# Who watches the landing of the gathers in the first edge sweep of a graph network

### What is the reference?

```
h = relu(layernorm(x))
# layer 0: GATv2 attention, 4 heads of 64
m     = leaky_relu((h @ W_l + b_l)[src] + (h @ W_r + b_r)[dst] + edge_attr @ W_e, 0.2)
alpha = softmax over the edges of each dst of einsum('ehf,hf->eh', m, att)
out   = segment_sum((h @ W_l + b_l)[src] * alpha, dst).mean(heads) + bias
x     = x + relu(batchnorm(out))
# layer 1: mean aggregation
h = relu(layernorm(x))
x = x + segment_mean(h[src], dst) @ w_l.T + h @ w_r.T + b
```

### What does the change do?

SyncE waits for the landing of a quad of gathers ahead of the edge loads of the slot quad with the same number, raises `landed`, and gives GpSimd a token (`told`) for each four quads; GpSimd takes a token per sixteen gathers, of which four stand ready at the start, and brings down the quads' semaphores (`g1`) itself. The loop of SyncE is cut in two, 24 whole turns and 2 written out, and the 16 semaphores are those that the third sweep uses as well. Register values that a wait goes by pass through a maximum with one, on ScalarE and on TensorE in the first and third sweep.

```diff
--- before.py
+++ after.py
@@ -135,6 +135,11 @@
             if self.n:
                 self.eng.wait_ge(self.s, self.n).then_inc(self.s, -self.n)
             self.n, self.eng = 0, None
+
+    def at_least_one(eng, out, value, top):
+
+        eng.reg_alu(out, value, 1, ALU.max)
+        return eng.snap(out, min_val=1, max_val=top)
 
     def take1(eng, sem):
         eng.wait_ge(sem, 1).then_inc(sem, -1)
@@ -491,12 +496,16 @@
         return [Flow(f"{name}{i}") for i in range(n)]
 
     NQ = G // 4
-    hs, landed = sems("hs", 16), nc.alloc_semaphore("landed")
+    g1, landed = sems("g1", 16), nc.alloc_semaphore("landed")
+    assert [q.num for q in g1] == list(range(g1[0].num, g1[0].num + 16))
+    for k in (0, 8):
+        Q.inc_swdge_sem(g1[k:k + 8], [64] * 8, mode="add")
     es, st, mr, mb, mf = flows("es", 8), flows("st", 8), flows("mr", 4), flows("mb", 2), flows("mf", 2)
-    gf, t_rdy, zo_rdy, oh_rdy, m_rdy, free1, wt_rdy, fin, hf, hc = flows("p1_", 10)
+    gf, t_rdy, zo_rdy, oh_rdy, m_rdy, free1, wt_rdy, fin, hf, hc, go, told = flows("p1_", 12)
 
 
     S.sem_inc(hf.s, 6)
+    S.sem_inc(told.s, 4)
     for q in st:
         S.sem_inc(q.s, 16)
     S.sem_inc(mf[1].s, 1)
@@ -561,10 +570,18 @@
     close(mb[0])
     def load_edges():
 
-        with S.Fori(0, NS // 64) as i:
+        def some(i, quads):
             et = Table(S, tabD[1:2, :], i, "e", NT * 128 - 128, 64)
             for j in range(64):
                 half = j // 16
+                if j % 4 == 0 and j // 4 < quads:
+                    q = j // 4
+                    if q % 4 == 0:
+                        take1(S, go.s)
+                    S.wait_ge(g1[q], 64)
+                    S.sem_inc(landed, 1)
+                    if q % 4 == 3:
+                        S.sem_inc(told.s, 1)
                 if j % 16 == 8:
                     mf[(half + 1) % 2].take(S)
                     load_rel_turned(ds(i * 4 + half + 1, 1), (half + 1) % 2)
@@ -574,21 +591,29 @@
                 S.dma_start(zring[:, j % 32, 1, :], ea[ds(et(j), 128), :]).then_inc(es[(j // 4) % 8].s, 16)
             close(*st, *mf)
 
+        whole_loops = NG3 // 64
+        with S.Fori(0, whole_loops) as i:
+            some(i, 16)
+        for i in range(whole_loops, NS // 64):
+            some(i, max(0, NG3 // 4 - 16 * i))
+
     def gather_sources():
 
         for t in range(NG3):
             q = t // 4
             if t == 256:
                 dAI.wait(Q)
+            if t % 16 == 0:
+                told.take(Q)
+                n = min(4, NG3 // 4 - q)
+                Q.inc_swdge_sem(g1[q % 16:q % 16 + n], [64] * n, mode="sub")
+                Q.sem_inc(go.s, 1)
             if t % 4 == 0:
                 hf.take(Q)
             at_src = first_src[:, t:t + 1] if t < 256 else more_src[:, t - 256:t - 255]
             Q.indirect_dma_start(HT[:, (t % G) * F:(t % G) * F + F], None, hD, bass.IndirectOffsetOnAxis(at_src, 0)
-                                 ).then_inc(hs[q % 16], 16)
-            if t % 8 == 7 or t == NG3 - 1:
-                for done in range(q - t % 8 // 4, q + 1):
-                    Q.wait_ge(hs[done % 16], 64 * (done // 16 + 1)).then_inc(landed, 1)
-        close(hf)
+                                 ).then_inc(g1[q % 16], 16)
+        close(hf, told)
 
     def score_products():
 
@@ -626,7 +651,7 @@
 
     def keep_turned():
 
-        needs = [A.alloc_register(f"na{q}") for q in range(16)]
+        needs, need = [A.alloc_register(f"na{q}") for q in range(16)], A.alloc_register("nd")
         offs = [A.alloc_register(f"ha{j}") for j in range(16)]
 
         def source_row(reg, slot):
@@ -646,7 +671,7 @@
                         A.load(offs[0:n], ringD[0:1, ds(i * 64 + 4 * q + 16, n)])
                     if p % 2 == 0:
                         gf.take(A)
-                        A.wait_ge(landed, A.snap(needs[q], min_val=1, max_val=NG3 // 4))
+                        A.wait_ge(landed, at_least_one(A, need, needs[q], NG3 // 4))
                     for k in (2 * (p % 2), 2 * (p % 2) + 1):
                         ins = source_row(offs[4 * (q % 4) + k], 4 * q + 4 + k)
                         if k == 0:
@@ -1211,10 +1236,6 @@
     sa.wait(V)
     W3 = lmS.rearrange("p (w t) f -> p w t f", t=2)
     sg.on(Q.memset(lmS, 0.0))
-    g1 = sems("g1", 16)
-    assert [q.num for q in g1] == list(range(g1[0].num, g1[0].num + 16))
-    for k in (0, 8):
-        Q.inc_swdge_sem(g1[k:k + 8], [64] * 8, mode="add")
     gf, o3_rdy, go3, oh_free, seen = flows("p3_", 5)
     i3 = flows("i3_", 4)
     landed3, flushed, placed = (nc.alloc_semaphore(n) for n in ("landed3", "flushed", "placed"))
@@ -1541,7 +1562,7 @@
             some(RING)
         some(NG3 % RING)
 
-    gate = [P.alloc_register(f"gt{q}") for q in range(16)]
+    gate, passed = [P.alloc_register(f"gt{q}") for q in range(16)], P.alloc_register("gp")
     SUMP = PS.rearrange("p k c -> p (k c)")
 
     def sums3():
@@ -1553,12 +1574,12 @@
             P.load(gate[8:16], spill_at[0:1, ds(i * 8, 8)])
             for j in range(64):
                 if j % 8 == 0:
-                    P.wait_ge(flushed, P.snap(gate[8 + j // 8], min_val=1, max_val=50 - BANKS))
+                    P.wait_ge(flushed, at_least_one(P, passed, gate[8 + j // 8], 50 - BANKS))
                 rows, sums = ahead(P, ring3[:, ds(row(j), 192)]), ahead(P, SUMP[:, ds(to(j), 192)])
                 if j % 4 == 0:
                     o3_rdy.take(P)
                 if j % 8 == 0:
-                    P.wait_ge(landed3, P.snap(gate[j // 8], min_val=1, max_val=NG3 // 4))
+                    P.wait_ge(landed3, at_least_one(P, passed, gate[j // 8], NG3 // 4))
                 ins = P.matmul(sums, oh3[:, (j // 4) % ONES, j % 4, :], rows, start=False, stop=False,
                                skip_group_check=True)
                 if j % 4 == 0:
@@ -1579,7 +1600,7 @@
                                 ).then_inc(o3_rdy.s, 1)
             close(oh_free)
 
-    ends_r = [A.alloc_register(f"en{g}") for g in range(16)]
+    ends_r, ended = [A.alloc_register(f"en{g}") for g in range(16)], A.alloc_register("ed")
     dO = dsem()
     outv = out.rearrange("(b p) f -> p b f", p=128)
 
@@ -1587,7 +1608,7 @@
 
         if g % 16 == 0:
             A.load(ends_r, ends_i[0:1, g:g + 16])
-        A.wait_ge(placed, A.snap(ends_r[g % 16], min_val=1, max_val=NS // 4))
+        A.wait_ge(placed, at_least_one(A, ended, ends_r[g % 16], NS // 4))
         for u in range(2):
             b = 2 * g + u
             ins = A.activation(SUMS[:, b, :, :].rearrange("p t f -> p (t f)"), PS[:, g % BANKS, u * 192:u * 192 + 192],
```

### Where does the old version spend its time?

The page is one execution under the profiler, slowest core; times in us unless marked ns, Lnnn a source line. Parts: engine busy times, 40 slices in busy tenths (PEclk is TensorE's granted clock), DMA queues, the critical chain, the costliest instruction groups (busy, mean ns, idle before and its releaser), DMA issues. The chain is left out here.

```text
span 5954.0 us, 73916 instructions
## 1 busy us (share of the span) xinstructions
PE 3650.6 (61%) x15077; PEld 2428.4 (41%) x15078; DVE 3069.5 (52%) x6656; ACT 1484.3 (25%) x6132; POOL 3619.3 (61%) x3589
## 2 busy tenths in 40 slices
PE   5888887777778787749999999832112222221222
PEld 3666666666666666524444445621000000000000
DVE  7655555555555555589999999861111111111112
ACT  2222222222222222256666664520000000000000
POOL 3666666666666666525555554017777777777777
PEclk9998989999999999969999999865555555555555
DMA  7443434333333333323333333141111111111112
GB/s 122 122 118 109 116 110 114 110 113 111 111 113 111 113 112 111 108 89 112 109 111 109 111 110 87 29 69 39 40 40 40 40 40 40 40 40 40 40 40 59
DMA packets 618643, 505.61 MB, mean 85 GB/s; under 512 B 433544, under 2 KB 446882, under 8 KB 618183
## 3 DMA queue, kind: packets, MB, share of 16 engines
q1 hardware_dynamic: 431914, 254.52, 16.0%
q0 software_dynamic: 101184, 130.04, 9.8%
q10 hardware_dynamic: 85341, 118.99, 5.9%
HBM read 374.02 MB, written 128.35 MB: 84 GB/s over the span
## 5 line engine op out<-in xcount | busy, mean ns | idle before, releaser
L1535 POOL DMA_INDIRECT BR<-g2D,mS x1564 | 1479.2, 946 | 703.3 <-issue 694.4
L586 POOL DMA_INDIRECT BR<-hD,AL x1308 | 1245.4, 952 | 767.5 <-issue 328.9
L1562 PE MATMUL PS<-BR,ZR 128*128 x1664 | 389.5, 339 | 1551.4 <-SPq L1512 1515.6
L616 PE MATMUL PS<-Wz,BR 128*128 128x264 f32 x3328 | 1116.2, 419 | 129.4 <-issue 91.5
L679 DVE SCALAR_TENSOR_TENSOR PS<-PS,a 128x528 f32<-128x528 f32 x832 | 596.0, 716 | 1098.3 <-PE PS L617 1084.7
L1577 DVE TENSOR_TENSOR ZR<-PS,ZR 128x512 bf16<-128x512 f32 x416 | 286.9, 691 | 1610.7 <-PE PS L1562 1610.3
L617 PE MATMUL PS<-BR 128*128 x3328 | 1084.7, 410 | 0.0
L940 PE MATMUL PS<-BR,ZR 128*128 128x329 f32 x3328 | 1028.5, 469 | 26.9 <-POOL BR L926 20.9
L1562 PEld LDWEIGHTS PS<-BR,ZR 128*128 128x128 bf16 x1664 | 173.1, 104 | 1767.8 <-SPq L1512 1563.2
L926 POOL TENSOR_TENSOR BR<-ZR,BR 128x768 f32<-128x768 f32 x416 | 615.5, 1480 | 417.7 <-ACT BR L912 415.8
L954 DVE TENSOR_TENSOR BR<-BR,PS 128x329 f32 x1664 | 813.5, 489 | 20.3 <-PE PS L940 13.7
(11 more groups left out here) (280 smaller groups left out, 2327.5 us busy)
## 6 DMA issues: line engine op xcount, KB each, us to landing
zD<-ZR ACTq DMA_DIRECT2D x416, 256.0 KB, 2.1
ZR<-zD SPq DMA_DIRECT2D x416, 256.0 KB, 2.6
BR<-relD SPq DMA_DIRECT2D x105, 512.0 KB
ZR<-ea SPq DMA_DIRECT2D x1664, 32.0 KB
BR<-g2D,mS POOLq DMA_INDIRECT x1564, 2.4
BR<-hD,AL POOLq DMA_INDIRECT x1308
AL<-hD SPq DMA_DIRECT2D x28, 224.0 KB, 2.6
BR<-hD,lmS POOLq DMA_INDIRECT x256
```

Source lines behind the costliest of these rows:

```text
L586: Q.indirect_dma_start(HT[:, (t % G) * F:(t % G) * F + F], None, hD, bass.IndirectOffsetOnAxis(at_src, 0)).then_inc(hs[q % 16], 16)
L616: P.matmul(m, zo1[:, p % 2, (j % 2) * 128:(j % 2) * 128 + 128], Wz, start=True, stop=False)
L1535: Q.indirect_dma_start(ring3[:, j * 192:j * 192 + 192], None, g2D, bass.IndirectOffsetOnAxis(mS[:, (j // 16) % 4, j % 16:j % 16 + 1], 0)). ...
L1562: ins = P.matmul(sums, oh3[:, (j // 4) % ONES, j % 4, :], rows, start=False, stop=False, skip_group_check=True)
```

### What were the times without the change?

| what | value |
|---|---|
| time, median of 3 (range) | 5947.4 us (5946.83 to 5950.52) |
| span of the profiled execution | 5954.0 us |
| TensorE matmul busy | 3650.6 us (61%) |
| VectorE busy | 3069.5 us (52%) |
| ScalarE busy | 1484.3 us (25%) |
| GpSimd busy | 3619.3 us (61%) |
| gathers of the first sweep (L586), first and last start | 82.8 and 2505.7 us |

### What did the forecast say?

The prediction took GpSimd's gathers to set the first sweep's pace: 438 us gained there less 95 us given back behind the last gather is 343 us, giving 5605 us, range 5550 to 5700 us.

### Faster or slower?

The edit saved 5.2% of the run time.

The changed kernel takes 5637.3 us (median of 4 runs, 5635.76 to 5640.02) against 5947.1 us: ratio 0.948, 95% interval 0.9465 to 0.9492, 310 us less.

A forecast was written before the change was run, and what follows sets the result against it.

The forecast's parts named there:

- GpSimd sets the pace of the first sweep: First sweep: without the watch, gathers every 1.26 us instead of 1.54, 0.28 us on each of 1564, 438 us in all.
- How the stops were read: First sweep, 1000 to 2400 us: GpSimd stands after every eighth gather until the quads land, 193 stops of 1.6 us.
- The cost of tying slots to gathers: End of first sweep: about 100 slots and two quads left after the last gather, about 110 us against 15 before.
- TensorE, SyncE and ScalarE can follow: First sweep: TensorE needs 1.0 us a slot, SyncE 0.75 us an edge load; ScalarE's added instruction is off the path.
- The maximum with one: Clamps on wait registers: one ScalarE register instruction per quad, off the path.
- The later sweeps stay: Second and third edge sweeps: no change expected.
- The way to slower: First sweep: edge loads start only after landings; 2 us per sixteen slots not hidden, about 6155 us; slower given 0.04.

### Why was the prediction right, and which of its terms were off?

The main cause of the 310 us: GpSimd issued eight gathers and then stood still until the newest of them had landed; the change takes that standstill away. The idle time ahead of every eighth gather was 2.47 us in the mean before and is 0.30 us after, and the last gather of the first sweep starts 426.9 us earlier; 107.6 us of this are given back behind it. It is shown both ways. With the wait for the newest two quads put back into the changed kernel, all else kept, the time was 6136.0 us, and the gathers slowed from 1.26 to about 1.6 us each. With the watch left on GpSimd but turned to the pair of quads (groups of four gathers) before the newest, the time was 5536.0 us, and its waits for landings shrank to the 0.30 us that lie between any two gathers. So it is the standstill, not the engine that watches and not the notice by quads.

What the Trainium skill says of this, in the page "DMA: Bandwidth & Descriptors", section "Rules for kernel authors": to overlap a DMA with compute, issue it early and wait on its semaphore late. The runs agree: 1.54 us a gather before and about 1.6 with the wait put back, 1.26 with it one pair later or on another engine. Its section "Anatomy of one DMA — SWDGE (gpsimd) path" puts the fixed part of a DMA issued by GpSimd at about 2.0 us. In the run with the standstill put back a gather took 2.2 us at the least and 2.4 us in the median from issue to landing, a little over that.

Point by point:

- GpSimd sets the pace of the first sweep, and would go at the third sweep's 1.26 us once the watch is gone: right, 317 gathers in 400 us are 1.26 us each. The term was 438 us, and the last gather starts 426.9 us earlier. GpSimd's idle time between the gathers fell by as much as was forecast, from 935.1 to 496.5 us or by 438.6 us (the wait ahead of the first gather left out). The 11 us that are missing lie elsewhere: the gathers themselves took 8.6 us more (1497.5 us busy against 1488.8), and the first one starts 3.1 us later (85.9 against 82.8 us).
- How the stops were read: the place was right, count and length were not. The prediction had 193 stops of 1.6 us between 1000 and 2400 us, but the 106 waits "until a landing" among them hold many of the ordinary 0.30 us between two gathers. In that stretch 114 eighths start, with 2.45 us ahead of each. The sum of the forecast went by the pace and not by this count, so the slip cost nothing.
- The cost of tying slots to gathers: the mechanism was right, the size too small, and this is the term that was furthest off for its size. A tile whose edges belong to two blocks of destinations is worked on in two slots, so 1564 gathers feed 1664 slots. SyncE now goes on to a quad of slots only when the quad of gathers with the same number has landed, so the surplus of slots is left for the end. The prediction had about 110 us behind the last gather where about 15 were before, 95 us given back. It is 126.0 us against 18.4, or 107.6 us given back. The number of slots was near (about 112 by the matmul records, 100 and two quads foreseen). But they took 1.13 us each (127 us over 112), with TensorE busy for 1.03 us of that, where two slots side by side in the timeline had given 1.0 us. That the tie is the cause is shown: with SyncE's 391 waits for landings spread evenly over its 416 quads of slots the rest shrank to 30.9 us, and the kernel took 5543.9 us.
- TensorE, SyncE and ScalarE can follow: right. TensorE was 87% busy (346.34 of 400 us) and did wait for edge loads, but GpSimd went on. With the watches spread it went at 1.19 us a slot and held that too.
- The maximum with one that a register passes through before a wait goes by it costs nothing: right, alone it gave 1.0002 of the time (0.9993 to 1.0012).
- The later sweeps stay: right, from the last score sum to the end it is 3429.9 us before and 3431.3 us after.
- The way to slower, edge loads that lose their lead: it exists, as TensorE waited 82.0 us in 900 us for edge loads, where the kernel before has no such row. It was hidden under GpSimd's pace, and the gathers didn't pay for it. The price that the prediction set on it, 208 us and about 6155 us in all, was added to the kernel before, as if nothing were gained on the gathers. Added to its own forecast it would have given 5813 us, still faster than before.

The sum of the prediction was 438 us gained less 95 us given back, 343 us; the sweep became 319.3 us shorter. Of the difference, 11 us lie in the gathers and 13 us in what is left behind them. Both errors go the same way, so neither hid the other. The profiled spans differ by 317.9 us, the medians by 310 us, as the profiled execution of the kernel before was 7 us longer than its median and that of the changed kernel 1 us shorter. So 5637.3 us stand against the 5605 us forecast.

Taken together, by the starts of the last gather and of the last score sum in the profiles:

| kernel | last gather, us | last score sum, us | between, us | time, us |
|---|---|---|---|---|
| before | 2505.7 | 2524.1 | 18.4 | 5947.1 |
| before with the maximum with one (the clamps) alone | 2501.9 | 2521.2 | 19.3 | 5951.8 |
| changed | 2078.8 | 2204.8 | 126.0 | 5637.3 |
| changed, standstill put back | 2579.1 | 2709.6 | 130.5 | 6136.0 |
| changed, 391 watches over 416 quads | 2083.3 | 2114.2 | 30.9 | 5543.9 |
| before with the clamps, GpSimd watches one pair later | 2090.7 | 2107.7 | 17.0 | 5536.0 |

### What carries over to other kernels?

An engine that issues transfers and watches them should not wait for its newest one while it has more to issue: here that took 0.28 us of 1.54 us a gather. First look one step further back in the same queue; moving the watch to another engine is only needed if that doesn't do. Where the watch goes into another engine's loop, check that the two loops count the same things: 391 quads tied one to one to 416 left the difference to be run after the last gather, a quarter of the gain. And read the pace of a stretch from hundreds of its steps, idle time and all, not from two of them. Idle time that a profile puts down to an engine isn't always a wait for it: the releaser named is the one that came last, and counting what had been given and taken shows whether anything was short.

### What did the runs show that was not expected?

- Over a stretch of 127 us at granted clock 1.00 a slot took TensorE 1.13 us, with 1.03 us of it busy, while two slots side by side in a timeline take 1.0 us.
- After an idle time of 2.24 us the same pair of matmul records takes 1.08 us and, some pairs later, 0.61 us (timeline of the changed kernel, PE's idle before it in brackets). The granted clock is 0.57 from 1513.6 to 1517.3 us and 1.00 from 1517.7 to 1525 us:

```profile
1513.70 0.41 PE L628 MATMUL PS<-C,ZR 128*128 128x128 f32 x2 [2.24 <-DMA ZR<-ea]
...
1513.94 1.08 PE L641 MATMUL PS<-Wz,BR 128*128 128x264 f32 x2
...
1517.72 0.61 PE L641 MATMUL PS<-Wz,BR 128*128 128x264 f32 x2
```

  Fewer such stops show in the granted clock of the sweep: 0.93 before, 0.96 after, 0.97 with the watches spread, 0.87 with the standstill put back. While gathers are issued GpSimd's pace hides this, so none of it is in the sum.
